# Adjacency times x in three passes of rounded halves instead of one full-precision product

**Profiler page.** One profiled execution on the slowest core, in us unless ns is written; L12 is line 12 of the kernel. 1 busy time (PEld: TensorE's weight loads), 2 busy tenths in 40 slices (PEclk: granted clock), 3 DMA queues, 4 the chain that ended last, 5 costly groups with the idle time before them and its releaser, 6 DMA issues.

```text
span 472.2 us, 9898 instructions
## 1 busy us (share of the span) xinstructions
PE 452.3 (96%) x3477; PEld 368.1 (78%) x3477; DVE 363.9 (77%) x769; ACT 363.7 (77%) x976; POOL 230.2 (49%) x260
## 2 busy tenths in 40 slices
PE   8999999999999999999999999997999999999972
PEld 7899999867777899999888878775777777777651
DVE  1787778887867777777665567757899999999875
ACT  3688888886676766666666656659999999999994
POOL 1033333455454534433332213332379999999765
PEclk9999999999999999999999999999999999999996
DMA  6332111100000000000000000000103113111003
GB/s 173 119 90 62 46 44 44 44 1 0 1 2 0 0 2 0 1 0 2 0 1 0 0 19 28 24 22 5 44 3 91 47 47 89 51 47 46 26 24 89
DMA packets 30508, 15.73 MB, mean 33 GB/s; under 512 B 1120, under 2 KB 30464, under 8 KB 30464
## 3 DMA queue, kind: packets, MB, share of 16 engines
q1 hardware_dynamic: 30112, 15.01, 11.3%
q10 hardware_dynamic: 352, 0.15, 0.1%
HBM read 10.96 MB, written 4.19 MB: 32 GB/s over the span
## 4 chain that ended last, share of the span: by engine, by line
PE 79%; ACT 9%; DVE 7%; issue 2%; POOL 1%; ACTq 0%; POOLq 0%; DVEq 0%
PE bank L615 17%; PE bank L616 17%; PE bank L617 17%; ACT probs L1098 5%; PE bank L828 3%; PE bank L842 3%; PE bank L626 3%; PE bank L649 3%; PE bank L636 3%; PE bank L757 2%; PE bank L780 2%; DVE neg_max L1313 2%; PE bank L799 2%; PE bank L864 2%; PE bank L768 2%
## 5 line engine op out<-in xcount | busy, mean ns | idle before, releaser
L1045 ACT ACTIVATE gate<-bank,gate_bias 128x512 f32<-128x512 f32 (+1 forms) x182 | 112.7, 666 | 22.1 <-PE bank L617 21.1
L1098 ACT ACTIVATE probs<-bank,neg_max 128x128 f32<-128x128 f32 x240 | 84.8, 410 | 4.3 <-DVE neg_max L1313 4.3
L505 POOL TENSOR_TENSOR cell<-gate,cell 128x512 f32<-128x512 f32 (+1 forms) x32 | 43.1, 1348 | 80.2 <-ACT gate L1045 80.1
L615 PE MATMUL bank<-state_hi,wih_lo 128*128 128x512 f32 (+1 forms) x182 | 71.6, 393 | 1.5 <-ACT gate L1000 0.9
L617 PE MATMUL bank<-state_hi,wih_hi 128*128 128x512 f32 (+1 forms) x182 | 70.9, 390 | 0.0
L616 PE MATMUL bank<-state_lo,wih_hi 128*128 128x512 f32 (+1 forms) x182 | 70.9, 390 | 0.0
L1051 ACT ACTIVATE cell_tanh<-cell 128x512 f32<-128x512 f32 (+1 forms) x50 | 30.7, 613 | 50.5 <-DVE cell L1294 45.9
L1098 ACT ACTIVATION_READ_ACCUMULATOR probs<-bank,neg_max 128x1 f32 x240 | 59.7, 249 | 0.0
L615 PE MATMUL bank<-hid_hi,whh_lo 128*128 128x512 f32 (+1 forms) x128 | 49.8, 389 | 0.0
L616 PE MATMUL bank<-hid_lo,whh_hi 128*128 128x512 f32 (+1 forms) x128 | 49.0, 383 | 0.0
L617 PE MATMUL bank<-hid_hi,whh_hi 128*128 128x512 f32 (+1 forms) x128 | 48.9, 382 | 0.0
(11 more groups left out here) (146 smaller groups left out, 1071.8 us busy)
## 6 DMA issues: line engine op xcount, KB each, us to landing
xr<-in_x SPq DMA_DIRECT2D x32, 256.0 KB, 2.9
out_dram<-res SPq DMA_DIRECT2D x15, 256.0 KB, 2.4
w_raw<-in_L_gnn_Wih SPq DMA_DIRECT2D x4, 256.0 KB, 3.7
w_raw<-in_L_gnn_Whh SPq DMA_DIRECT2D x3, 256.0 KB, 3.3
out_dram<-res_last SPq DMA_DIRECT2D x2, 128.0 KB, 2.3
wqkv<-in_L_gnn_W SPq DMA_DIRECT2D x1, 192.0 KB, 2.7
wg<-in_L_gnn_Wg ACTq DMA_DIRECT2D x2, 64.0 KB, 2.3
bg_rows<-in_L_gnn_bg SPq DMA_DIRECT2D x2, 64.0 KB, 5.1
```

Source lines behind the costliest of these rows:

```text
L505: pool.tensor_tensor(c, columns(gate[j.turn][GATE_F], j.p), c, ALU.mult).then_inc(kept_done, 1)
L615: pe.matmul(out_bank, lo, x_hi, start=first, stop=False)
L1045: act.activation(columns(gate[j.turn][k], p), columns(bank[:, j.banks + k, :], p), GATE_FUNCTION[k], bias=gate_bias[:, 4 * (p - 1) + k:4 * ...
L1098: e = act.activation(probs[h][:, b, :], bank[:, S_BANK[h], batch(b)], ACT.Exp, bias=neg_max[:, h, b:b + 1], accum_out=den[q][:, b * HEADS ...
```

**Old kernel.**

| what | value |
|---|---|
| time, median of 3 | 473.57 us (473.18 to 475.01) |
| time of the profiled execution | 474.01 us |
| its span | 472.2 us |
| mean granted TensorE clock | 0.992 |
| TensorE matmul busy | 452.3 us (96%) |
| TensorE weight load busy | 368.1 us (78%) |
| VectorE busy | 363.9 us (77%) |
| ScalarE busy | 363.7 us (77%) |
| GpSimd busy | 230.2 us (49%) |

**Task.**

```python
h = jax.nn.relu(jnp.einsum('ts,bsh->bth', adj, x @ Wg0 + bg0))
h = jax.nn.relu(jnp.einsum('ts,bsh->bth', adj, h @ Wg1 + bg1))
for p in range(1, MAX_SKIP + 1):
    nw = Tv // p
    wins = h[:, :nw * p, :].reshape(Bv * nw, p, Hd)
    last = _lstm_last(Wih[p - 1], Whh[p - 1], bih[p - 1], bhh[p - 1], wins)
    idx = jnp.arange(nw) * p + (p - 1)
    h = h.at[:, idx, :].set(last.reshape(Bv, nw, Hd))
...
x = _layernorm(x + _L0_gnn_ref(x, adj, ...), axis=-1)
x = _layernorm(x + _L1_gnn_ref(x, L1_gnn_W, adj), axis=-1)
```

**Modification.** The first two groups keep the full-precision product. From the third on, GpSimd writes `x_hi` (x times one, rounded on the write) and `x_lo` (x minus `x_hi`), each 128 x 512, in one buffer each, and TensorE forms low times high, high times low and high times high for each batch, 128 columns each. VectorE splits the transposed adjacency once, in the second group's pass. The reload of an x buffer waits for the split of its group and no longer for the product. To make room, `b_sum` moves into a part of `state` that is still unused.

```diff
--- before.py
+++ after.py
@@ -179,6 +179,7 @@
         minus_half = sb(ctx, "minus_half", [P, GB])
         eps = sb(ctx, "eps", [P, GB])
         exp_eps = sb(ctx, "exp_eps", [P, GB])
+        ones = sb(ctx, "ones", [P, GB, 1])
 
         lstm_mem = ExitStack()
         wih_hi.append(weights(lstm_mem, "wih_hi", MAX_SKIP))
@@ -207,8 +208,10 @@
         SHIFTED = (HEADS - 1) * P // BATCH
         adj_shifted = state[:, 0:SHIFTED, :].rearrange("k t b -> k (t b)").rearrange("k (h j) -> k h j", j=P)
         b_raw = state[0:4 * MAX_SKIP, SHIFTED:SHIFTED + 4, :].rearrange("k t b -> k (t b)").rearrange("k (n j) -> k n j", n=2)
-        b_sum = sb(gcn_mem, "b_sum", [4 * MAX_SKIP, P])
+        b_sum = state[0:4 * MAX_SKIP, SHIFTED + 4:SHIFTED + 6, :].rearrange("k t b -> k (t b)")
         ax = [sb(gcn_mem, f"ax{q}", [P, GB * STEPS]) for q in range(2)]
+        x_hi, x_lo = sb(gcn_mem, "x_hi", [P, GB, DIM], F32R), sb(gcn_mem, "x_lo", [P, GB, DIM], F32R)
+        adj_hi, adj_lo = sb(gcn_mem, "adj_hi", [P, P], F32R), sb(gcn_mem, "adj_lo", [P, P], F32R)
         pre0 = [sb(gcn_mem, f"pre0{q}", [P, GB, DIM]) for q in range(2)]
         h0 = [sb(gcn_mem, f"h0{q}", [P, GB, DIM]) for q in range(2)]
         ah_hi = [sb(gcn_mem, f"ah_hi{q}", [P, GB * STEPS], F32R) for q in range(2)]
@@ -268,6 +271,13 @@
         ah_mm, ah_hi_done, ah_lo_done, hw_mm, pre1_done, hi1_done, lo1_done = (
             sem(s) for s in ("ah_mm", "ah_hi_done", "ah_lo_done", "hw_mm", "pre1_done", "hi1_done", "lo1_done"))
 
+        adj_hi_done, adj_lo_done, x_hi_done, x_split = (sem(s) for s in ("adj_hi_done", "adj_lo_done", "x_hi_done", "x_split"))
+
+        WHOLE = 2
+
+        def whole(g):
+            return isinstance(g, int) and g < WHOLE
+
         wT_mm, w_hi_done, w_lo_done = sem("wT_mm"), sem("w_hi_done"), sem("w_lo_done")
         bias_sum, bias_mm, bias_done = sem("bias_sum"), sem("bias_mm"), sem("bias_done")
 
@@ -406,7 +416,10 @@
 
             def load_x(g, q):
 
-                reach(sp, ax_mm, g - 1)
+                if g < 2 + WHOLE:
+                    reach(sp, ax_mm, g - 1)
+                else:
+                    sp.wait_ge(x_split, g - 2 - WHOLE + 1)
                 sp.dma_start(xr[q][:], x_groups[g]).then_inc(x_in[q], 16)
 
             load_x(0, 0)
@@ -473,9 +486,19 @@
 
             pool.memset(minus_half[:], -0.5).then_inc(half_made, 1)
             pool.memset(eps[:], EPS).then_inc(half_made, 1)
-            pool.wait_ge(half_made, 2)
+            pool.memset(ones[:], 1.0).then_inc(half_made, 1)
+            pool.wait_ge(half_made, 3)
             pool.wait_ge(shifted_in, 16 * 2 * (HEADS - 1))
             pool.tensor_scalar(mask[:, 1:HEADS, :], adj_shifted, 0.0, MASKED, ALU.is_equal, ALU.mult).then_inc(mask_made, 1)
+
+            def split_x(g, q):
+                if not exists(g) or whole(g):
+                    return
+                pool.wait_ge(x_in[q], g * 8 + (16 - 8 * q))
+                pool.wait_ge(ax_mm, g)
+                pool.tensor_tensor(x_hi[:], xr[q][:], ones[:].to_broadcast([P, GB, DIM]), ALU.mult).then_inc(x_hi_done, 1)
+                pool.wait_ge(x_hi_done, g - (WHOLE - 1))
+                pool.tensor_tensor(x_lo[:], xr[q][:], x_hi[:].bitcast(F32), ALU.subtract).then_inc(x_split, 1)
 
             def pass1_hi(g, q):
                 if not exists(g):
@@ -491,6 +514,7 @@
                                   ALU.subtract).then_inc(pass1_done, 1)
 
             def graph_body(g, q):
+                split_x(g, q)
                 pass1_hi(g - 4, q)
                 pass1_lo(g - 4, q)
 
@@ -620,10 +644,18 @@
 
                 if not exists(g):
                     return
-                pe.wait_ge(x_in[q], g * 8 + (16 - 8 * q))
                 reach(pe, ax_copied, g)
-                for b in range(GB):
-                    mm = pe.matmul(bank[:, AX_BANK, b * P:(b + 1) * P], xr[q][:, b, :], adjT[:], start=True, stop=True)
+                if whole(g):
+                    pe.wait_ge(x_in[q], g * 8 + (16 - 8 * q))
+                    for b in range(GB):
+                        mm = pe.matmul(bank[:, AX_BANK, batch(b)], xr[q][:, b, :], adjT[:], start=True, stop=True)
+                else:
+                    if isinstance(g, int) and g == WHOLE:
+                        pe.wait_ge(adj_lo_done, 1)
+                    pe.wait_ge(x_split, g - (WHOLE - 1))
+                    for b in range(GB):
+                        mm = product(bank[:, AX_BANK, batch(b)], x_hi[:, b, :], x_lo[:, b, :], adj_hi[:], adj_lo[:],
+                                     True, True)
                 mm.then_inc(ax_mm, 1)
 
             def adj_h(g, q):
@@ -685,7 +717,7 @@
                     return
                 if n == 0:
                     pe.wait_ge(bias_sum, 1)
-                    pe.transpose(bank[:, LSTM_BIAS_BANK, 0:4 * MAX_SKIP], b_sum[:],
+                    pe.transpose(bank[:, LSTM_BIAS_BANK, 0:4 * MAX_SKIP], b_sum,
                                  ident[0:4 * MAX_SKIP, 0:4 * MAX_SKIP]).then_inc(bias_mm, 1)
                 pe.wait_ge(w_in[n], 16)
                 reach(pe, w_lo_done, n)
@@ -1191,7 +1223,7 @@
             dve.wait_ge(prep_pe, 1)
             dve.tensor_copy(adjT[:], bank[:, 0, 0:P]).then_inc(adjT_done, 1)
             dve.wait_ge(lstm_biases_in, 16 * 2)
-            dve.tensor_tensor(b_sum[:], b_raw[:, 0, :], b_raw[:, 1, :], ALU.add).then_inc(bias_sum, 1)
+            dve.tensor_tensor(b_sum, b_raw[:, 0, :], b_raw[:, 1, :], ALU.add).then_inc(bias_sum, 1)
 
             def keep_biases(g):
                 if not isinstance(g, int) or g > 1:
@@ -1202,6 +1234,9 @@
                 if g == 1:
                     dve.wait_ge(wg1_hi_done, 1)
                     dve.tensor_tensor(wg1_lo[:], wg1[:], wg1_hi[:].bitcast(F32), ALU.subtract).then_inc(wg1_lo_done, 1)
+                    dve.tensor_copy(adj_hi[:], adjT[:]).then_inc(adj_hi_done, 1)
+                    dve.wait_ge(adj_hi_done, 1)
+                    dve.tensor_tensor(adj_lo[:], adjT[:], adj_hi[:].bitcast(F32), ALU.subtract).then_inc(adj_lo_done, 1)
 
             def add0(g, q):
                 if not exists(g):
@@ -1246,7 +1281,7 @@
                 if isinstance(g, int) and g == 0:
 
                     dve.wait_ge(mask_made, 2)
-                    dve.wait_ge(bias_sum, 1)
+                    dve.wait_ge(bias_mm, 1)
                 dve.wait_ge(tanh1_done, g + 1)
                 dve.wait_ge(gate1_done, g * 3 + 3)
                 dve.tensor_tensor(group_states(state, g), gate1[q][2][:].rearrange("k (b t) -> k b t", b=GB),
```

**Effect.** New time over old: 1.1149, so slower.

The changed kernel takes 527.88 us (median of four, 526.64 to 530.38), the kernel before 473.70 us in the same comparison. The ratio is 1.1149, 95% interval 1.1133 to 1.1165: 54 us slower. The profiled execution has a span of 524.4 us.

A forecast was written before the change was run, and what follows sets the result against it. TensorE was taken to set the graph stage's time. 473.6 us before, plus 6.2 for the short passes and 2.0 for the start, gave 481.8 us, range 473.5 to 500.5.

The forecast's parts named there:

- What the short passes cost: Graph stage, TensorE: three 128-column passes at 111 ns make 333 ns a batch, 111 ns more, 6.2 us over 56 batches.
- the start: Group 2's first product: GpSimd must split x first, moving it from 12.78 to about 15 us, 2 us lost.
- The reason given for the 111 ns: TensorE's short passes: the weight load (record 188 ns, full precision 191 ns), not the columns (about 58 ns), sets the pace.
- The forecast's case of 222 ns a pass: Graph stage: each short pass costs a whole full-precision product, 444 ns a batch, end near 500 us; no separate chance given.
- both fit: Later groups: GpSimd's present two and two new operations make about 4.8 us of a 5.5 us period, hidden by TensorE's work.

**Why the prediction was wrong.**

**The main cause of the measured outcome is a wait that runs in a ring, made by the order of GpSimd's list.** In the changed kernel GpSimd splits the next group's x only behind its split of an older group's LSTM states. Those states are made by VectorE behind an addition that needs TensorE's second-weights product, which TensorE issues behind the adjacency product. And the next adjacency product waits for the split of x. One turn takes 9.2 us at full clock, where TensorE had needed 5.5 to 5.9 us for a group, and TensorE waited eleven times for the split of x, 24.4 us in all. With only the state split put one group later in GpSimd's list, everything else kept, the kernel took 484.2 us instead of 527.9. With the wait kept and the product left in full precision it took 521.9 us.

**What the short passes cost: right.** The forecast was that a pass of 128 columns on rounded halves takes the 111 ns of a full-precision instruction, so 0.44 us more for a group and 6.2 us in all. In the changed kernel the passes stand at 0.11 us each in the chain at full clock. With the twelve passes kept for every group, but only one group's x split, so that no later group waits for GpSimd, the steady period was 5.91 us against 5.47, and the kernel took 483.2 us: 9.4 us over the kernel before, where these passes and the start had been put at 8.2. The reason given for the 111 ns, that the weight load sets the pace, was not shown by any run: the load records kept their 0.19 us, but a slower pace of each column in a pass of 128 than in one of 512 would look the same. The forecast's case of 222 ns a pass did not come.

The Trainium skill's page "TensorE: Matmul & The Clock Gate", section "Back-to-back issue gap", has about 81 ns per matmul for a stream of loads and matmuls at 128 columns. The trace has 111 ns for these rounded float32 operands, and the measurement decides.

**The start: nearly right in size, half right in cause.** 2 us were forecast for the wait for GpSimd's first split. Group 2's product began 1.8 us late, but the one that came last was VectorE's split of the adjacency, finished 0.6 us after GpSimd's halves. The small subtraction ahead of it had taken 1.01 us beside GpSimd's work instead of 0.29; by these numbers GpSimd's halves would otherwise have come last (an estimate).

**That GpSimd's two state operations and the two new ones "both fit", hidden by TensorE's other work: this step failed.** It compared sums: GpSimd's four operations, 4.8 us, with a period of 5.5 us. Whether they fit into the time was not the question, and they do: with the state split one group later GpSimd is busy for 4.1 to 4.4 us of 5.91. The question was when the engine may begin. The kernel before showed it. Its waits from 30 to 88 us (who waited for whom: us in total, times, longest us) have:

```profile
POOL state_hi L484 <- DVE state L1252: 33.5, 10, 3.9
```

and one of its periods has, in the timeline (start, duration, engine, instruction):

```profile
57.90 1.05 PE L626 MATMUL bank<-adjT,xr 128*128 128x128 f32 x8
...
60.44 1.09 DVE L1252 TENSOR_TENSOR state<-gate,cell_tanh 128x512 f32 x1
...
62.68 1.29 POOL L490 TENSOR_TENSOR state_lo<-state,state_hi  x1 [0.17 <-POOL state_hi L484]
```

The states were ready at 61.53 us, GpSimd's two operations on them ended at 63.97 us, and the next adjacency product began at 63.37 us, 5.47 us after the one shown. Two more operations of 1.0 and 1.3 us behind them end near 66.4 us, 3 us too late. From 57.90 us on that is a turn of 8.5 us, and of 8.9 us with TensorE's extra 0.4 us (an estimate). The measured turn at full clock was 9.17 us; the second of GpSimd's two operations on x took 1.6 us in it, not 1.3. So this sum could have been made from the timeline of the kernel before.

**For the clock the forecast had no term.** It fell, and added to the loss. Next to the turn of 9.17 us at full clock stands one of 10.11 us where the clock averaged 0.83; 0.85 of the 0.94 us between them are in TensorE's part of the ring. It is a consequence: with nothing changed but the place of the state split in GpSimd's list, the mean clock came back from 0.955 to 0.993.

So of 52.2 us of span, the eleven periods from group 4 to group 15 lose 46.1 us. Eleven times 0.44, 4.8 us, are the short passes, and about 41 us the ring with the slower clock inside it. The forecast had the 6.2 us and the start, and not the ring; 500.5 us at the top of its range allowed for dearer passes only.

**What to carry to other kernels.**

Before giving an engine more work that another engine will wait for, don't compare its busy time with the period: take one period of the timeline and ask what stands ahead of the new work in that engine's list, and what that waits for. If it waits, over any number of engines, for the consumer's own work of the same period, the wait is a ring, and its length is the new period. In such a case, move the work that nobody needs soon one period later in the list. Here it takes four lines, and it gave back 44 of 54 us. The change still loses: with the ring open the kernel took 484.2 us against 473.7, as the twelve short passes cost more than the eight full-precision instructions, 0.44 us a group, and the start comes on top.

**What the runs showed of the hardware.**

**A VectorE operation with both inputs in SBUF is slower beside GpSimd's splits.** These are VectorE's groups from 35 to 85 us in the kernel whose state split stands one group later in GpSimd's list (count, busy us, mean ns, idle before):

```profile
L1289 DVE TENSOR_TENSOR state<-gate,cell_tanh 128x512 f32 x6 | 11.6, 1926 | 2.9 <-ACT cell_tanh L1041 2.9
L1278 DVE TENSOR_TENSOR cell<-gate 128x512 f32<-128x512 f32 x8 | 8.9, 1107 | 0.0
L1262 DVE TENSOR_TENSOR pre<-bank,bias 128x512 f32<-128x512 f32 x8 | 5.5, 686 | 2.5 <-PE bank L643 2.5
```

and in the kernel that keeps the short passes but splits only one group's x, so that GpSimd splits no x in that stretch:

```profile
L1275 DVE TENSOR_TENSOR cell<-gate 128x512 f32<-128x512 f32 x8 | 6.4, 805 | 3.1 <-ACT gate L1031 3.1
L1286 DVE TENSOR_TENSOR state<-gate,cell_tanh 128x512 f32 x6 | 6.4, 1066 | 0.0
L1259 DVE TENSOR_TENSOR pre<-bank,bias 128x512 f32<-128x512 f32 x9 | 6.2, 691 | 11.5 <-PE bank L638 11.5
```

The product of two SBUF tiles goes from 1066 to 1926 ns, the other from 805 to 1107, while the addition with one input in PSUM keeps its 690. In the start of the changed kernel the small subtraction of 128x128 took 1.01 us beside GpSimd's `x_lo`, 0.29 us before. In the changed kernel GpSimd pays too: its subtraction for `x_lo` takes 1.26 to 1.79 us there, and 1.27 to 1.29 us with the state split one group later. In that kernel TensorE's own work hides most of VectorE's loss; where VectorE or GpSimd sets the time, it has to be counted.

The Trainium skill's page "SBUF — State Buffer", section "Who interferes with whom", says that a VectorE instruction with two SBUF inputs contends with a GpSimd instruction that reads SBUF, and by the same section one with at most one such input, outside the modes that use both of VectorE's port pairs, does not. The trace agrees, by 1926 against 1066 ns and by 686 against 691 ns.

**TensorE's short passes follow the granted clock.** In the chain of waits of the changed kernel from 50 to 70 us the pace falls in the middle of one group's passes:

```profile
56.92 0.11 PE bank L641
57.03 0.13 PE bank L639
57.16 0.21 PE bank L640
57.37 0.21 PE bank L641
```

The window just behind (window, length; busy us and number of instructions of TensorE's matmuls and weight loads, VectorE, ScalarE and GpSimd; granted clock, DMA share, GB/s):

```profile
57.10:59.50 2.40, 2.40 (x10) 2.00 (x10) 0.49 (x1) 1.11 (x2) 0.00 (x0) 0.50 0.30 86
```

The granted clock is 0.50 there, which is 1.2 of 2.4 GHz. 0.11 us become 0.21, and the 512-column passes of the second weights behind them go from 0.24 to 0.43 us. So the pace of the short passes, whether load or columns set it, follows the granted clock.
